# Three of sixteen states' products of du and B made by ScalarE and TensorE, and du by VectorE

**Profiler page.** One profiled execution on the slowest core, in us unless ns is written; L12 is line 12 of the kernel. 1 busy time (PEld: TensorE's weight loads), 2 busy tenths in 40 slices (PEclk: granted clock), 3 DMA queues, 4 the chain that ended last, 5 costly groups with the idle time before them and its releaser, 6 DMA issues. The chain is left out here.

```text
span 1710.6 us, 27193 instructions
## 1 busy us (share of the span) xinstructions
PE 1424.3 (83%) x7023; PEld 824.8 (48%) x7023; DVE 1426.2 (83%) x2037; ACT 1083.6 (63%) x2195; POOL 1272.3 (74%) x1105
## 2 busy tenths in 40 slices
PE   3588889888888888888888888774299999999966
PEld 1233334333333343333433433332299989999932
DVE  3699999999998999999999989895377777777735
ACT  2765865866757667667576676654267666676635
POOL 3166688888887888888888878897476766777753
PEclk9699999999999999999999999987599999999989
DMA  6121222232322222323232223223444444444456
GB/s 74 57 75 61 90 88 102 86 118 79 112 91 98 92 99 86 113 86 110 81 104 98 99 86 110 73 79 97 116 120 134 128 121 134 131 129 128 110 225 267
DMA packets 120667, 183.33 MB, mean 107 GB/s; under 512 B 47604, under 2 KB 97408, under 8 KB 110279
## 3 DMA queue, kind: packets, MB, share of 16 engines
q1 hardware_dynamic: 95622, 133.56, 25.4%
q0 software_dynamic: 21440, 42.26, 7.2%
q10 hardware_dynamic: 3456, 5.79, 1.0%
HBM read 127.01 MB, written 56.47 MB: 107 GB/s over the span
## 5 line engine op out<-in xcount | busy, mean ns | idle before, releaser
L759 POOL TENSOR_TENSOR hc<-hs_wd,cs_bd 128x1024 f32<-128x1024 f32 x256 | 604.6, 2362 | 111.2 <-DVE hs_wd L940 67.0
L940 DVE TENSOR_TENSOR_SCAN hs_wd<-dA,pD 128x1024 f32<-128x1024 f32 x256 | 585.0, 2285 | 7.8
L1257 PE MATMUL pY<-hc,ident 128*128 128x512 f32 x1024 | 506.6, 613 | 2.8 <-POOL hc L759 2.0
L1504 POOL DMA_INDIRECT expert_out<-yo,xr x286 | 284.9, 996 | 129.8 <-issue 98.5
L929 DVE TENSOR_TENSOR pD<-du,pB 128x1024 f32<-128x1024 f32 x256 | 314.0, 1226 | 37.2 <-PE pB L1248 13.4
L1257 PEld LDWEIGHTS pY<-hc,ident 128*128 128x128 f32 x1024 | 198.0, 197 | 194.8 <-issue 176.2
L569 ACT ACTIVATE dA<-delta,a_neg 128x512 f32<-128x512 f32 x256 | 182.8, 714 | 138.6 <-DVE hs_wd L940 83.6
L821 POOL DMA_INDIRECT expert_rows<-rows,slu x224 | 227.3, 1015 | 51.5 <-issue 47.5
L1566 DVE TENSOR_SCALAR ut<-pU,bu 128x256 f32<-128x256 f32 x286 | 125.5, 480 | 112.2 <-PE pU L1634 111.8
L572 ACT ACTIVATE dA<-delta,a_neg 128x511 f32<-128x511 f32 x256 | 181.2, 708 | 0.0
L1650 PE MATMUL pO<-hs_wd,it 128*128 x1144 | 174.2, 288 | 0.0
(11 more groups left out here) (218 smaller groups left out, 2036.3 us busy)
## 6 DMA issues: line engine op xcount, KB each, us to landing
cs_bd<-c_rows SPq DMA_DIRECT2D x64, 1024.0 KB, 4.7
xr<-expert_rows SPq DMA_DIRECT2D x143, 194.0 KB
yk<-expert_out SPq DMA_DIRECT2D x16, 1024.0 KB, 7.2
expert_out<-yo,xr POOLq DMA_INDIRECT x286
xa<-in_L_attn_x_dram SPq DMA_DIRECT2D x16, 256.0 KB, 3.0
xb<-in_L_attn_x_dram SPq DMA_DIRECT2D x16, 256.0 KB, 3.2
x_mid<-x1s SPq DMA_DIRECT2D x16, 256.0 KB, 2.5
xm<-x_mid SPq DMA_DIRECT2D x16, 256.0 KB
```

The costliest lines, as they stand in the source:

```text
L759: nc.gpsimd.tensor_tensor(hc[:, n % RING].rearrange("p (h l) -> p h l", h=HALF), hs[:, n % RING].rearrange("p (h l) -> p h l", h=HALF), cs ...
L940: nc.vector.tensor_tensor_scan(hs[:, n % RING], dA[:, n % RING], pD[:], 0.0, ALU.mult, ALU.add).then_inc(S["h_done"], 1)
L1257: last = mm(pY[:, h * L:(h + 1) * L], ident[:], hc[:, n % RING, h * L:(h + 1) * L], start=(n == 0), stop=(n == NS - 1))
L1504: nc.gpsimd.indirect_dma_start(yk_d, bass.IndirectOffsetOnAxis(ap=ids[:, u, sx, ID:ID + 1], axis=0), yo[:, u % 4, sx, :], None, bounds_che ...
```

**Old kernel.**

| what | value |
|---|---|
| median of 3 runs | 1710.81 us (1708.28 to 1712.05) |
| profiled execution: time, span | 1712.5 us, 1710.6 us |
| granted TensorE clock, mean | 0.949 |
| busy in the span: PE, DVE, ACT, POOL | 83%, 83%, 63%, 74% |
| one batch, 619.99 to 688.50 us: PE, DVE, ACT, POOL busy | 59.54, 64.36, 46.11, 58.26 us of 68.51 |

**Computes.**

```python
xr = layer_norm(layer_norm(x)) @ in_proj_w          # 128 -> 512
xs, res = xr[..., :256], xr[..., 256:]
xs = silu(causal_depthwise_conv(xs, conv_w, conv_b))
dr, Bm, Cm = split(xs @ x_proj_w)                   # 128, 16, 16
delta = softplus(dr @ dt_proj_w + dt_proj_b)        # [batch, 512, 256]
deltaA  = exp(delta * A)                            # [batch, 512, 256, 16]
deltaBu = delta * Bm * xs                           # [batch, 512, 256, 16]
h = deltaA[t] * h + deltaBu[t]                      # over 512 steps
y = sum over n of h * Cm + xs * D
out = (y * silu(res)) @ out_proj_w + residual
```

**Patch.** States 6, 8 and 14 no longer take their product from `drive`. B and `du` of the batch are turned by TensorE (`turn_b`, `turn_du`) so that time lies on the partitions, and are copied to SBUF by ScalarE (`keep_bt`, `keep_duT`, the latter over `az`). ScalarE scales four 128x256 parts by B's column of each of the three states (`scale_b`, into `ms` or over `zt`), and TensorE turns eight 128x128 blocks back into `pD` (`turn_back`), behind the scan before. `spread_b` and `drive` run for the thirteen other states. `du` is made by VectorE right behind `delta`, not by GpSimd, and the statistics of batch b + 2 move from state 9 to state 5.

```diff
@@ -292,6 +292,17 @@
         idb = sb("idb", [P, JT], U32)
+        turned_in = (6, 8, 14)
+        others = [n for n in range(NS) if n not in turned_in]
+        ORD, TRN = len(others), len(turned_in)
+        bt = sb("bt", [P, JT, NS])
+        ms = sb("ms", [P, JT, DI])
+        duT = az[:].rearrange("p (j c) -> p j c", j=JT)
+        ms_of = [ms, zt[:].rearrange("p (j c) -> p j c", j=JT), ms]
+
+        def ordinal(b, n):
+            return b * ORD + others.index(n)
+
         pY = ctx.enter_context(nc.psum_tensor("pY", [P, HALF * L], F32))
...
@@ -528,6 +539,7 @@
                 if h == 0 and not early(b, 1):
                     act.wait_ge(S["delta_ready"], b)
+                    act.wait_ge(S["tm_ps"], (b - 1) * TRN + 2)
                 act.wait_ge(S["dt_ps"], 2 * b + h + 1)
...
@@ -536,6 +548,7 @@
                 if not early(b, 1):
                     act.wait_ge(S["c_out"], b * 16)
+                    act.wait_ge(S["bt_ps"], b)
                 nc.scalar.activation(bcf[:], pQ[0:2 * NS, :], ACT.Copy
...
@@ -558,6 +571,34 @@
                 nc.scalar.activation(az[:], az[:], ACT.Ln, bias=one_col[:]
                                      ).then_inc(S["ln_ready"], 1)
+
+            def keep_bt(b):
+                act.wait_ge(S["bt_ps"], b + 1)
+                nc.scalar.activation(bt[:], pQ[:, 0:JT * NS].rearrange("p (j n) -> p j n", j=JT),
+                                     ACT.Copy).then_inc(S["bt_ready"], 1)
+
+            def keep_duT(b, half):
+                if half == 0:
+                    act.wait_ge(S["delta_ready"], b + 1)
+                act.wait_ge(S["dut_ps"], 2 * b + half + 1)
+                nc.scalar.activation(duT[:, 2 * half:2 * half + 2],
+                                     pQ[:].rearrange("p (j c) -> p j c", j=2), ACT.Copy
+                                     ).then_inc(S["dut_ready"], 1)
+
+            def scale_b(b, i):
+
+                if i == 0:
+                    act.wait_ge(S["bt_ready"], b + 1)
+                    act.wait_ge(S["dut_ready"], 2 * b + 2)
+                    if not early(b, 1):
+                        act.wait_ge(S["tm_ps"], b * TRN)
+                elif i == 2:
+                    act.wait_ge(S["tm_ps"], b * TRN + 1)
+                for j in range(JT):
+                    last = nc.scalar.activation(
+                        ms_of[i][:, j], duT[:, j], ACT.Identity,
+                        scale=bt[:, j, turned_in[i]:turned_in[i] + 1])
+                last.then_inc(S["ms_ready"], 1)
...
@@ -700,12 +741,23 @@
                     if ahead:
                         decay(*ahead)
+                    if n == 1:
+                        keep_bt(b)
+                    elif n == 3:
+                        keep_duT(b, 1)
+                        scale_b(b, 0)
+                    elif n == 4:
+                        scale_b(b, 1)
+                    elif n == 6:
+                        scale_b(b, 2)
                     if not early(b, 1):
                     if not late(b, 1):
                         pre(b + 1, 1 - p, n)
+                    if n == 2:
+                        keep_duT(b, 0)
                     if not late(b, 2):
...
@@ -761,14 +814,6 @@
                     cs[:, n % (2 * GROUP)].rearrange("p (o l) -> p o l", o=1).to_broadcast([P, HALF, L]),
                     ALU.mult).then_inc(S["hc_ready"], 1)
-
-            def pre_du(b, p):
-                pool.wait_ge(S["delta_ready"], b + 1)
-                if not early(b, 2):
-                    pool.wait_ge(S["dbu_ready"], (b - 1) * NS)
-                nc.gpsimd.tensor_tensor(du[:, p].rearrange("p h l -> p (h l)"), delta[:, p],
-                                        xs[:, p].rearrange("p h l -> p (h l)"), ALU.mult
-                                        ).then_inc(S["du_ready"], 1)
...
@@ -909,8 +951,6 @@
             def pre_stats(b, p):
                 dve.wait_ge(S["xa_in"], b * 16 + 16)
-                if not early(b, 2):
-                    dve.wait_ge(S["skip_ready"], b - 1)
                 stats(xa, st, S["pre"], b * PRE)
...
@@ -918,22 +958,32 @@
                 nc.vector.scalar_tensor_tensor(delta[:, p], zt[:], 0.0, az[:], ALU.max, ALU.add
                                                ).then_inc(S["delta_ready"], 1)
+                dve.wait_ge(S["delta_ready"], b + 1)
+                if not early(b, 2):
+                    dve.wait_ge(S["dut_ps"], 2 * (b - 1))
+                nc.vector.tensor_tensor(du[:, p].rearrange("p h l -> p (h l)"), delta[:, p],
+                                        xs[:, p].rearrange("p h l -> p (h l)"), ALU.mult
+                                        ).then_inc(S["du_ready"], 1)
                 if n == 0:
                     dve.wait_ge(S["du_ready"], b + 1)
-                dve.wait_ge(S["b_ps"], g + 1)
+                i = ordinal(b, n)
+                dve.wait_ge(S["b_ps"], i + 1)
                 if not early(g, 1):
                 nc.vector.tensor_tensor(
                     pD[:].rearrange("p (h l) -> p h l", h=HALF), du[:, p],
-                    pB[n % 2][:].rearrange("p (o l) -> p o l", o=1).to_broadcast([P, HALF, L]),
+                    pB[i % 2][:].rearrange("p (o l) -> p o l", o=1).to_broadcast([P, HALF, L]),
                     ALU.mult).then_inc(S["dbu_ready"], 1)
             def scan(b, n):
                 g = b * NS + n
-                dve.wait_ge(S["dbu_ready"], g + 1)
+                if n in turned_in:
+                    dve.wait_ge(S["tm_ps"], b * TRN + turned_in.index(n) + 1)
+                else:
+                    dve.wait_ge(S["dbu_ready"], ordinal(b, n) + 1)
                 dve.wait_ge(S["da_ready"], g + 1)
...
@@ -1091,7 +1141,7 @@
                     elif n == 15:
                         post_sum(b - 1, 1 - p)
-                if n == 9 and not late(b, 2):
+                if n == 5 and not late(b, 2):
                     pre_stats(b + 2, p)
...
@@ -1105,7 +1155,7 @@
                     light(b, p, n)
                     after = following(b, p, n, 1)
-                    if after:
+                    if after and after[2] not in turned_in:
                         drive(*after)
...
@@ -1225,6 +1275,8 @@
             def pre_bc(b, p):
+                if not early(b, 1):
+                    pe.wait_ge(S["dut_ready"], 2 * b)
                 if not early(b, 2):
...
@@ -1240,13 +1292,46 @@
             def spread_b(b, p, n):
-                g = b * NS + n
+                i = ordinal(b, n)
                 if n == 0:
                     pe.wait_ge(S["s_ready"], b + 1)
-                if not early(g, 2):
-                    pe.wait_ge(S["dbu_ready"], g - 1)
-                mm(pB[n % 2][:], sel[:, n, :], bcs[:, p], start=True, stop=True
+                if not early(i, 2):
+                    pe.wait_ge(S["dbu_ready"], i - 1)
+                mm(pB[i % 2][:], sel[:, n, :], bcs[:, p], start=True, stop=True
                    ).then_inc(S["b_ps"], 1)
+
+            def turn_b(b):
+                if not early(b, 2):
+                    pe.wait_ge(S["rk_done"], b - 1)
+                for j in range(JT):
+                    last = nc.tensor.transpose(pQ[:, j * NS:(j + 1) * NS],
+                                               bcf[0:NS, j * P:(j + 1) * P], ident[0:NS, 0:NS])
+                last.then_inc(S["bt_ps"], 1)
+
+            def turn_du(b, p, half):
+                if half == 0:
+                    pe.wait_ge(S["du_ready"], b + 1)
+                    pe.wait_ge(S["bt_ready"], b + 1)
+                else:
+                    pe.wait_ge(S["dut_ready"], 2 * b + 1)
+                for i in range(2):
+                    j = 2 * half + i
+                    for h in range(HALF):
+                        last = nc.tensor.transpose(pQ[:, i * DI + h * P:i * DI + (h + 1) * P],
+                                                   du[:, p, h, j * P:(j + 1) * P], ident[:])
+                last.then_inc(S["dut_ps"], 1)
+
+            def turn_back(b, n):
+
+                i = turned_in.index(n)
+                pe.wait_ge(S["ms_ready"], b * TRN + i + 1)
+                pe.wait_ge(S["h_done"], b * NS + n)
+                for h in range(HALF):
+                    for j in range(JT):
+                        last = nc.tensor.transpose(
+                            pD[:, h * L + j * P:h * L + (j + 1) * P],
+                            ms_of[i][:, j, h * P:(h + 1) * P], ident[:])
+                last.then_inc(S["tm_ps"], 1)
...
@@ -1267,6 +1352,7 @@
                 if not early(b, 1):
                     pe.wait_ge(S["rk_done"], b)
+                pe.wait_ge(S["dut_ready"], 2 * min(b + 2, NB))
                 mm(pQ[:], ident[:], xk[:].rearrange("p j c -> p (j c)"), start=True, stop=False)
...
@@ -1366,10 +1452,12 @@
                 for n in range(NS):
                     second = following(b, p, n, 2)
-                    if second:
+                    if second and second[2] not in turned_in:
                         spread_b(*second)
```

(16 more changed lines are left out.)

**After the run.** The kernel now needs 2.4% more time.

The changed kernel takes 1752.61 us (median of 4 runs, 1750.45 to 1753.77) against 1709.55 us before in the same comparison: ratio 1.0245, 95% interval 1.0227 to 1.0263, so 43 us slower (1752.61 - 1709.55). Its profiled span is 1752.0 us against 1710.6.

A forecast was written before the change was run, and what follows sets the result against it. TensorE's full stretch and ScalarE's chain to state 13's product, not VectorE alone, set the period: 1.8 plus some 0.5 is 2.3 us a batch, times 14 or 15 about 33 us, slightly reduced to predict 1738 us (1698 to 1764, 8 in 10).

The forecast's parts named there:

- VectorE does not set the whole period: Scan stage: VectorE is busy 64.4 of 68.5 us a batch, but also waits for TensorE after state 12.
- savings at states 6 and 8: VectorE's savings from the products removed at these two states were to become a longer wait at state 13's product.
- The wait of 1.11 us: VectorE, after state 12, waits 1.11 us for TensorE's pB, which had itself waited 1.78 us for ScalarE's split of B.
- TensorE's full stretch: TensorE, gapless from first eviction to residual: added work makes residual, SiLU and the chain to state 13's product 1.8 us later.
- State 14: Gains nothing: du replaces the product and eight transposes come behind TensorE's other work; adds some 0.5 us a batch.
- ScalarE's load: ScalarE's twelve scaled copies were to take about 5.6 us a batch, mostly in its idle time.
- The way to the other side: TensorE and ScalarE absorb added work in idle time: 1.6 us times 16 gives 1685 us; faster by over 0.2%: 0.18.

**Why the prediction was right in its direction and where it missed.**

The time was forecast at 1738 us, in 1698 to 1764; it is 1752.6. The direction holds, and so does the reason that TensorE's row passes its delay on. A sequence lost 2.9 us where 2.3 were forecast, and three things were off: where TensorE's delay would show, the size and the cause of the loss at state 14, and TensorE's clock, which the forecast took as fixed.

**The main cause.** The products that the change takes from VectorE were worth almost nothing, and what it puts on TensorE and behind delta costs time. With the three products cut to a sliver and nothing added, the kernel before fell only from 1712.2 to 1704.4 us, though VectorE had three of its 1.23 us products less to do in each of 16 sequences. With du given back to GpSimd the changed kernel fell from 1752.6 to 1735.2 us. With TensorE's added transposes cut as well to a few and its wait for the copy of du removed, it came to 1708.5 us, though ScalarE still made all its scaled copies. So of the 43 us about 17 are du on VectorE (0.8 us a sequence at state 14; 0.4 at state 6, where the granted clock fell in all 13 sequences compared, and with du on GpSimd in 6 of them), and the rest, about 26, is what the change adds to TensorE's full row of matmuls, its wait for the copy of the turned du included.

**That VectorE does not set the whole period: right.** The forecast said that savings at states 6 and 8 would become a longer wait for state 13's product. In the kernel with the products cut, 2.1 us were saved at those states and 1.3 us came back as waiting for B at states 12 and 13. The wait of 1.11 us from which the forecast argued stood behind a fall of the clock; of the thirteen sequences compared (the third to the fifteenth), five have no such wait.

**That TensorE's full stretch passes its delay on: right, but it showed elsewhere.** The forecast put 1.8 us a sequence on the wait ahead of state 13. On TensorE that was the size: its wait for ScalarE's split of B ended 41.8 us after scan 0 in the kernel before, and 43.6 after it in the changed kernel with du on GpSimd (sequences without a fall of the clock up to there). On VectorE it did not first appear at state 13: scan 6 came 2.3 us later, of which 1.0 was made good because the statistics had moved into that wait, state 8 gained 0.2, and only 0.4 appeared at state 13: 1.6 us in all. That this lies so near 1.8 is in part chance, as the clock adds to one place and takes from the other (below). The transposes for state 6 waited first, for TensorE to come to them: in one sequence scan 5 ended at 662.08 us and they began at 664.62. When they were put ahead of a projection, scan 6 came 1.7 us earlier and scan 8 followed 1.8 us later, and the kernel stayed at 1755.5 us.

**State 14: mis-sized, 0.5 us forecast, 1.32 measured.** The step that failed is that du merely replaces the product and that the extra comes from TensorE's transposes. The product had stood ahead of delta (the softplus result from which du is made) and had cost nothing, since it ran while delta could not: delta reads two operands from SBUF, and in all fifteen cases with a GpSimd product of the states with C beside it, delta ended 1.1 us after that product, in either kernel. With the product gone delta took 3.4 us in place of 2.3, and du's 1.2 us came on top in full. With du on GpSimd the distance from scan 13 to scan 14 fell from 10.5 to 9.7 us; with the transposes thinned as well, to 9.3, near the 9.2 of before.

**TensorE's clock: not in the forecast.** Matmul durations were taken as fixed. In all thirteen sequences of the changed kernel the granted clock fell to 1.2 GHz after TensorE's wait behind scan 15. Such a fall makes scan 6 0.87 us later: with du on GpSimd, where only some sequences have it, the distance was 6.04 us with the fall and 5.17 without. A fall ahead of state 13 costs the changed kernel 1.7 us (6.29 in place of 4.59), in 3 of 13 sequences. There the kernel before had more of it: 8 of 13 sequences have a fall, with distances of 4.3 to 4.7 us in five and 5.8 to 6.4 in three; the five without one have 3.65. So without a fall ahead of state 13 the distance grew by 0.94 us (3.65 to 4.59); the averages, 4.60 and 4.99, differ by only 0.4.

When TensorE's wait for the copy of the turned du was removed by making the copy earlier, scan 6 came 1.14 us earlier, but 10 of 13 sequences then had the fall ahead of state 13 (0.85 us on average), and the kernel stayed at 1754.6 us. The Trainium skill, TensorE: Matmul & The Clock Gate, Part 1, describes the gate as set by how busy TensorE has recently been. The traces agree so far that each fall in these sequences of the kernel before and the changed one stands behind idle time of 1.8 to 2.5 us; but 13 such idle times in the kernel before, and 3 in the changed one, brought no fall.

**ScalarE's load, that it fits into idle time: right.** Twelve scaled copies were estimated at 5.6 us a sequence and took about 5.0 (1.69 us for four, overlapped at their ends with what follows); leaving out nine of the twelve, in the kernel with du on GpSimd, changed the time by 1.5 us, within the spread.

**The way to the other side** (idle time absorbs the added work, 1685 us) lies below even what the kernel reached with the products cut and nothing added, 1704 us, and no run came below that.

**What to carry to other kernels.**

Before work is moved off the busiest engine, cut it to a sliver and see what the kernel gives back: here an engine at 94% of its period (64.4 of 68.5 us) gave 0.4% for three sixteenths of its products. Find the engine whose instructions follow one another without a gap up to the next hand-over, and charge it for every matmul that the move adds, and for every wait that it must now keep in its order. An instruction that runs while its successor is locked out is free: read what the end of the successor is tied to, not how long it takes.

**What the runs showed of the hardware.**

- VectorE's delta (two SBUF inputs, 1.19 us alone) ended 1.08 to 1.10 us after the end of a GpSimd product of SBUF operands in all 30 cases of the two traces, with shown durations from 1.4 to 3.4 us. The same GpSimd product did not lengthen VectorE's product of du and `pB`, whose second input is in PSUM: 1.23 us at 608.38, beside it.
- Eight turns of 128x128 f32 took 1.03 us as a row, and held TensorE for 0.87 us (664.62 to 665.49 in the changed kernel), at the full clock.
- A fall of the granted clock lasted 3.5 to 7.5 us here and cost nothing, 0.87 us or 1.7 us in the changed kernel by where it lay: a shift that took 1.14 us off one wait raised another by 0.85, because more falls came onto the chain. The same idle time of 1.91 us behind scan 15 was followed by a fall in 6 of 13 sequences of one run and by none in the other 7.
